# Feed-forward stage of a gated cross-attention block: order of two ScalarE and two GpSimd operations, waits by halves, and more slots and banks

### What is the reference?

```
def activation_quant(x):                 # int8, one scale a row
    s = 127 / clip(max(abs(x), axis=-1), 1e-5)
    return clip(round(x * s), -128, 127) / s
def bit_linear(x, w): return activation_quant(x) @ weight_quant(w).T     # w: -1, 0, 1
h = silu(bit_linear(x, w_gate)) * bit_linear(x, w_up)    # 512 -> 2048
h = ln_weight * (h * rsqrt(mean(h * h) + 1e-6))
return bit_linear(h, w_down)                             # 2048 -> 512
x = x + tanh(g_ffn) * ffn(layernorm(x))
```

### Which lines change?

On ScalarE `hidden_int` moves from behind chunk 3's silu to directly behind `hidden_round`. On GpSimd `hidden_rstd` moves ahead of `weighted` of chunk 0. The down projection waits for each transposed half by a semaphore of its own instead of for both. `sg` and `hf` have a slot for each of the four chunks instead of two; the up product has four banks of PSUM instead of two, the down product two instead of one. VectorE's order and SyncE's order stay as they are.

```diff
-        sg = sb("sg", [P, 2, CH], F32)
-        hf = sb("hf", [P, 2, CH], F32)
+        sg = sb("sg", [P, NC, CH], F32)
+        hf = sb("hf", [P, NC, CH], F32)
...
-        Gp, Up, Yp = ps[0:2], ps[2:4], ps[6]
+        Gp, Up, Yp = ps[0:2], ps[2:6], ps[6:8]
...
+        hT_in = [sem(f"hT_in{half}") for half in range(2)]
...
-                    sp.dma_start_transpose(hT[...], hq[...]).then_inc(hT_in, 16)
+                    sp.dma_start_transpose(hT[...], hq[...]).then_inc(hT_in[half], 16)
...
             # GpSimd
             def step(t, i, has=(1, 1, 1, 1, 1)):
+                if last:
+                    hidden_rstd(t - 1, 1 - i)
                 if now:
                     weighted(t, i, 0)
-                if last:
-                    hidden_rstd(t - 1, 1 - i)
...
             # ScalarE
             def hidden_int(t, i):
                 wait(act, hs_done["round"], t + 1)
-                wait(act, hT_in, 32 * (t - 1))
                 for half in range(2):
+                    wait(act, hT_in[half], 16 * (t - 1))
...
             def silu(t, i, c):
                 n = NC * t + c
                 wait(act, g_done, n + 1)
-                wait(act, h_done, n - 1)
+                wait(act, h_done, n - NC + 1)
...
                 if last:
                     hidden_round(t - 1, 1 - i)
+                    hidden_int(t - 1, 1 - i)
                 if now:
                     square(t, i, 1)
                     silu(t, i, 3)
-                if last:
-                    hidden_int(t - 1, 1 - i)
-                if now:
                     square(t, i, 2)
...
             # VectorE, hidden
-                wait(dve, z_done, n - 1)
-                wait(dve, sq_done, n - 1)
+                wait(dve, z_done, n - NC + 1)
+                wait(dve, sq_done, n - NC + 1)
...
             # TensorE
-                for w, bank, gone, done in ((wgT, Gp, silu_done, g_done), (wuT, Up, h_done, u_done)):
-                    wait(pe, gone, n - 1)
+                for w, bank, gone, count, done in ((wgT, Gp[c % 2], silu_done, n - 1, g_done), (wuT, Up[c], h_done, n - NC + 1, u_done)):
+                    wait(pe, gone, count)
...
-            def down(t):
-                wait(pe, y_out, t)
-                wait(pe, hT_in, 32 * (t + 1))
+            def down(t, i):
+                wait(pe, y_out, t - 1)
                 for k in range(KI):
-                    last = nc.tensor.matmul(Yp[:, :], hT[:, k, :], wdT[:, k, :], start=(k == 0), stop=(k == KI - 1))
+                    if k % (KI // 2) == 0:
+                        wait(pe, hT_in[k // (KI // 2)], 16 * (t + 1))
+                    last = nc.tensor.matmul(Yp[i][:, :], hT[:, k, :], wdT[:, k, :], start=(k == 0), stop=(k == KI - 1))
```

More of the change, by code:

```diff
@@ L1024, in feed_forward @@
         hs_done = {n: sem(f"h_{n}") for n in ("max", "sum", "veps", "rstd", "allmax", "clip", "inv", "scale", "dq", "round", "int")}
-        hT_in, y_done, y_out, stored = (sem(n) for n in ("hT_in", "fy_done", "fy_out", "stored"))
+        y_done, y_out, stored = (sem(n) for n in ("fy_done", "fy_out", "stored"))
+        hT_in = [sem(f"hT_in{half}") for half in range(2)]
         block = ctx.enter_context(nc.Block())
@@ L1083, in turn_h @@
                     wait(sp, hs_done["int"], 2 * t + half + 1)
-                    sp.dma_start_transpose(hT[:, half * 8:half * 8 + 8, :], hq[:, i, half * I // 2:(half + 1) * I // 2]).then_inc(hT_in, 16)
+                    sp.dma_start_transpose(hT[:, half * 8:half * 8 + 8, :], hq[:, i, half * I // 2:(half + 1) * I // 2]).then_inc(hT_in[half], 16)
             turn_x(0, 0)
@@ L1128, in weighted @@
                     wait(pool, hs_done["int"], 2 * (t - 1))
-                nc.gpsimd.tensor_tensor(z[:, i, c * CH:(c + 1) * CH], hf[:, c % 2, :], lnw[:, c * CH:(c + 1) * CH], ALU.mult).then_inc(z_done, 1)
+                nc.gpsimd.tensor_tensor(z[:, i, c * CH:(c + 1) * CH], hf[:, c, :], lnw[:, c * CH:(c + 1) * CH], ALU.mult).then_inc(z_done, 1)
             def step(t, i, has=(1, 1, 1, 1, 1)):
                 x2, x1_, now, last, _ = has
+                if last:
+                    hidden_rstd(t - 1, 1 - i)
                 if now:
                     weighted(t, i, 0)
-                if last:
-                    hidden_rstd(t - 1, 1 - i)
                 if x2:
@@ L1168, in square @@
                 wait(act, sq_done, n - 1)
-                nc.scalar.activation(junk[:, c % 2, :], hf[:, c % 2, :], ACT.Square, accum_out=hst[:, i, 4 + c:5 + c]).then_inc(sq_done, 1)
+                nc.scalar.activation(junk[:, c % 2, :], hf[:, c, :], ACT.Square, accum_out=hst[:, i, 4 + c:5 + c]).then_inc(sq_done, 1)
             def hidden_int(t, i):
                 wait(act, hs_done["round"], t + 1)
-                wait(act, hT_in, 32 * (t - 1))
                 for half in range(2):
+                    wait(act, hT_in[half], 16 * (t - 1))
                     cols = slice(half * I // 2, (half + 1) * I // 2)
@@ L1180, in silu @@
                 wait(act, g_done, n + 1)
-                wait(act, h_done, n - 1)
+                wait(act, h_done, n - NC + 1)
                 if c == 0:
                     wait(act, xs_done["dq"], 2 * t + 2)
-                nc.scalar.activation(sg[:, c % 2, :], Gp[c % 2][:, :], ACT.Silu, scale=xdq[:, i, 0:1]).then_inc(silu_done, 1)
+                nc.scalar.activation(sg[:, c, :], Gp[c % 2][:, :], ACT.Silu, scale=xdq[:, i, 0:1]).then_inc(silu_done, 1)
             def step(t, i, has=(1, 1, 1, 1, 1)):
@@ L1258, in hidden @@
                 wait(dve, u_done, n + 1)
-                wait(dve, z_done, n - 1)
-                wait(dve, sq_done, n - 1)
-                nc.vector.scalar_tensor_tensor(hf[:, c % 2, :], Up[c % 2][:, :], xdq[:, i, 1:2], sg[:, c % 2, :],
+                wait(dve, z_done, n - NC + 1)
+                wait(dve, sq_done, n - NC + 1)
+                nc.vector.scalar_tensor_tensor(hf[:, c, :], Up[c][:, :], xdq[:, i, 1:2], sg[:, c, :],
                                                ALU.mult, ALU.mult).then_inc(h_done, 1)
@@ L1297, in result @@
                 wait(dve, y_done, t + 1)
-                nc.vector.scalar_tensor_tensor(slot, Yp[:, :], hst[:, i, 15:16], slot, ALU.mult, ALU.add).then_inc(y_out, 1)
+                nc.vector.scalar_tensor_tensor(slot, Yp[i][:, :], hst[:, i, 15:16], slot, ALU.mult, ALU.add).then_inc(y_out, 1)
             def step(t, i, has=(1, 1, 1, 1, 1)):
@@ L1352, in gate_up @@
                     wait(pe, xT_in[i], x_landed(t, i))
-                for w, bank, gone, done in ((wgT, Gp, silu_done, g_done), (wuT, Up, h_done, u_done)):
-                    wait(pe, gone, n - 1)
+                for w, bank, gone, count, done in ((wgT, Gp[c % 2], silu_done, n - 1, g_done), (wuT, Up[c], h_done, n - NC + 1, u_done)):
+                    wait(pe, gone, count)
                     for k in range(KD):
-                        last = nc.tensor.matmul(bank[c % 2][:, :], xT[:, i, k, :], w[:, k, c * CH:(c + 1) * CH], start=(k == 0), stop=(k == KD - 1))
+                        last = nc.tensor.matmul(bank[:, :], xT[:, i, k, :], w[:, k, c * CH:(c + 1) * CH], start=(k == 0), stop=(k == KD - 1))
                     last.then_inc(done, 1)
-            def down(t):
-                wait(pe, y_out, t)
-                wait(pe, hT_in, 32 * (t + 1))
+            def down(t, i):
+                wait(pe, y_out, t - 1)
                 for k in range(KI):
-                    last = nc.tensor.matmul(Yp[:, :], hT[:, k, :], wdT[:, k, :], start=(k == 0), stop=(k == KI - 1))
+                    if k % (KI // 2) == 0:
+                        wait(pe, hT_in[k // (KI // 2)], 16 * (t + 1))
+                    last = nc.tensor.matmul(Yp[i][:, :], hT[:, k, :], wdT[:, k, :], start=(k == 0), stop=(k == KI - 1))
                 last.then_inc(y_done, 1)
@@ L1376, in step @@
                 if last2:
-                    down(t - 2)
+                    down(t - 2, i)
                 if now:
```

### What did one profiled run look like?

How to read it: one execution, slowest core, us unless ns; L and a number is a source line. 1 busy time by engine, 2 the same in 40 slices (tenths; PEclk the granted TensorE clock), 3 DMA queues, 4 the chain that set the end, 5 groups by cost and what they waited for, 6 DMA issues and landing times. The chain is left out here.

```text
span 2193.2 us, 38794 instructions
## 1 busy us (share of the span) xinstructions
PE 2037.8 (93%) x13792; PEld 1345.5 (61%) x13824; DVE 1524.6 (70%) x3902; ACT 997.9 (46%) x2288; POOL 337.7 (15%) x388
## 2 busy tenths in 40 slices
PE   1389999999999999999999999999999959999997
PEld 0156777777777777777777777777777733333332
DVE  2577666666667676677777777777666648888884
ACT  4544344343343343443433434334333327777775
POOL 0000000000000000000000000000000017777774
PEclk9699999999999999999999999999999979999999
DMA  7433344444433444354544444554442443444443
GB/s 264 144 95 59 73 93 91 90 92 90 101 83 97 83 97 87 92 115 101 126 102 116 107 107 113 113 111 104 80 101 59 104 128 68 99 108 103 105 96 79
DMA packets 522964, 223.53 MB, mean 102 GB/s; under 512 B 469936, under 2 KB 474032, under 8 KB 522672
## 3 DMA queue, kind: packets, MB, share of 16 engines
q1 hardware_dynamic: 522800, 221.36, 43.6%
HBM read 87.03 MB, written 23.07 MB: 50 GB/s over the span
## 5 line engine op out<-in xcount | busy, mean ns | idle before, releaser
L546 ACT ACTIVATE QK<-ps 128x512 f16<-128x512 f32 x256 | 152.9, 597 | 967.3 <-PE ps L877 967.3
L888 PE MATMUL ps<-w_v,xcT 128*128 128x512 f16 x1536 | 377.1, 383 | 71.3 <-DVE w_v L691 48.5
L877 PE MATMUL ps<-xcT,w_q 128*128 128x256 f16 x3072 | 378.5, 273 | 20.7 <-DVE w_q L691 20.7
L877 PE MATMUL ps<-xcT,w_k 128*128 128x256 f16 x3072 | 377.8, 273 | 0.0
L923 PE MATMUL ps<-w_o,OT 128*128 128x512 f16 x1536 | 375.9, 381 | 0.0
L877 PEld LDWEIGHTS ps<-xcT,w_q 128*128 128x128 f16 x3072 | 301.1, 98 | 110.8 <-DVE w_q L691 21.2
L877 PEld LDWEIGHTS ps<-xcT,w_k 128*128 128x128 f16 x3072 | 300.9, 98 | 35.1
L777 DVE SCALAR_TENSOR_TENSOR QK<-ps,QK 128x512 f16<-128x512 f32 x256 | 176.8, 691 | 194.7 <-ACT QK L546 194.7
L554 ACT ACTIVATE Pf<-ps,nb_,bscl 128x256 f32<-128x256 f32 x512 | 283.6, 562 | 40.6 <-DVE nb_ L757 40.2
L888 PEld LDWEIGHTS ps<-w_v,xcT 128*128 128x128 f16 x1536 | 149.8, 99 | 208.6 <-issue 69.2
L923 PEld LDWEIGHTS ps<-w_o,OT 128*128 128x128 f16 x1536 | 151.0, 98 | 180.6 <-issue 3.5
(11 more groups left out here) (107 smaller groups left out, 1870.0 us busy)
## 6 DMA issues: line engine op xcount, KB each, us to landing
xraw<-in_x_dram SPq DMA_DIRECT2D x16, 512.0 KB, 4.2
craw<-in_ctx_dram SPq DMA_DIRECT2D x16, 512.0 KB, 3.8
VO<-in_L_xattn_Wo_dram SPq DMA_DIRECT2D x8, 1024.0 KB, 6.1
resid<-in_x_dram SPq DMA_DIRECT2D x16, 512.0 KB, 4.2
PT<-Ps SPq DMA_TRANSPOSE x512, 2.5
x<-resid SPq DMA_DIRECT2D x16, 512.0 KB, 3.0
VO<-in_L_ffn_w_gate_dram SPq DMA_DIRECT2D x32, 256.0 KB, 3.0
VO<-in_L_ffn_w_up_dram SPq DMA_DIRECT2D x32, 256.0 KB, 2.9
```

Source lines behind the costliest of these rows:

```text
L877: done = nc.tensor.matmul(QKp[i % 2][:, side * S:(side + 1) * S], w[:, pw, kt, i * P:(i + 1) * P], xcT[:, par, side, pm, kt, :], start=(kt ...
L888: done = nc.tensor.matmul(bank[:, :], xcT[:, par, 1, pm, kt, t * P:(t + 1) * P], w_view["v"][:, pw, kt, group * 512:(group + 1) * 512], st ...
```

### What were the times without the change?

| what | us |
|---|---|
| time, median of 3 runs (2192.42 to 2196.92) | 2195.45 |
| the profiled execution: its time | 2194.96 |
| its span | 2193.2 |
| TensorE busy from 1900 to 2000 us | 95.04 of 100 |
| VectorE, ScalarE, GpSimd busy in the same 100 us | 82.64, 75.74, 72.88 |
| 16 matmuls of one down projection at full clock | 3.63 |

### What happened to the run time?

Slower: a run takes 2.0% more time than it did.

| | us |
|---|---|
| before, median of 5 runs (2192.07 to 2196.92) | 2194.64 |
| changed, median of 5 runs (2233.27 to 2240.97) | 2238.43 |
| the changed kernel's profiled execution: time | 2233.27 |
| its span | 2231.4 |

The ratio is 1.0196, with an interval of 1.018 to 1.0211: the change makes the kernel 2% slower. The profile puts the lengthening in the feed-forward stage. These are the lines of the changed kernel that answer to the earlier trace rows, ScalarE in the timeline of 1950 to 1982 us: rounding, integers, chunk 3's silu, next rounding.

A forecast was written before the change was run, and what follows sets the result against it. The prediction took a VectorE and GpSimd cycle through the scale as the bound, with TensorE behind it. 2195.5 + 43.5 for 29 lengthened periods - 2 at the end = 2237 us; it predicted 2236, between 2210 and 2250.

The forecast's parts named there:

- What drives the period: Feed-forward stage: VectorE and GpSimd close the 11.51 us cycle through the scale; TensorE, at 10.9 us, comes behind and has slack.
- the rival that TensorE's waits drive it: Feed-forward stage: removing TensorE's bank and transposed-row waits cuts the period from 11.51 to 10.9 us, time 2177; faster 0.12.
- The integers (the magic number taken off again) ahead of chunk 3's silu: ScalarE: silu starts 4.7 us behind the rounding instead of 2.62, so VectorE's product waits, plus 0.95 us a tile.
- The power first on GpSimd: GpSimd: 0.57 us of power ahead of chunk 0's weighting pushes weighting, maximum and scale back by about 0.55 us.
- The sum: Feed-forward stage: both moves add 1.5 us a tile, a period of 13.0 us, 43.5 us over 29 periods.
- The end: Last two down projections: starting on the first transposed half saves some 1.3 us each; with shifted integers, 2 us off.

### Why was the prediction right?

The forecast was 2236 us, 2210 to 2250, slower; measured 2238.43. The main cause: each tile of the feed-forward stage waits for the scale of the hidden rows of the tile before, and so the stage is a repeating cycle that closes over this scale; both moved operations came to lie on it. The period of the cycle went from 11.51 to 12.98 us. With the integers put back alone the kernel took 2207.9 us, with the power put back alone 2221.38, with both put back 2192.49, where the kernel before took 2194.99. The mechanism was forecast and not only the number. That the two numbers lie 2 us apart is in part luck, as the changed kernel's own runs lie up to 7.7 us apart.

- **What drives the period.** The forecast said VectorE and GpSimd, not TensorE, though TensorE is busy 95 of 100 us. The runs bear that out: with the new slots, banks and half waits alone the period stayed at 11.51 us, and the kernel took 2192.49 us, not the 2177 us of the rival that TensorE's waits drive it. TensorE does run close behind: three stretches of 3.63 us are 10.9 of the 11.51 us. The Trainium skill, "Perfetto Trace Analysis", Identifying the Most-Contended Engine, says that matmul busy time is no good measure of how near TensorE is to its limit, and takes the share of peak arithmetic and the weight loads' busy time instead. The trace agrees that busy time misleads: with the buffers it fell from 95.04 to 91.77 of 100 us at the same count of matmuls. The weight loads, busy 38.4 of 100 us before, do not show here how little room there was. The same page says under Optimization Strategy that a gap which repeats on the engine that should be saturated can mean too little buffer space; here more buffers moved TensorE's gaps and left the period as it was.
- **The integers (the magic number taken off again) ahead of chunk 3's silu.** Forecast: the silu starts 4.7 us behind the rounding, and VectorE's product waits for it, plus 0.95 us. Measured: 4.73 us, a wait of 0.99 us at the product. With the power put back, this move alone gives a period of 12.46 us, plus 0.95. The silu came 2.11 us later; it had been done 1.21 us before the product needed it, so only the rest counts. The forecast took the product's place, 4.50 us behind the rounding, as it was measured; what held it there was VectorE's own list and its waits for GpSimd.
- **The power first on GpSimd.** Forecast: plus 0.55 us, since it used to run beside chunk 0's maximum. Measured with the integers put back: 12.02 us, plus 0.51. Moved forward, the power is ready sooner, but it was not what the scale waited for: VectorE's order had chunk 0's maximum ahead of the scale, and that needs GpSimd's weighting, which the power now delays. With the maximum moved behind chunk 2's product, the period fell from 12.98 to 11.23 us and the kernel took 2180.41 us, less than before the change.
- **The sum.** Over both put back, the power costs 15.4 us, the integers 28.9, together 44.3; the kernel with both costs 45.9. They add because they lie one behind the other on one cycle. 29 periods of 1.51 us measured are 43.75 us; forecast 43.5.
- **The end.** Forecast 2 us off, of which 1.3 us for each of the last two down projections from starting on the first transposed half. Measured 1.58 us off from the thirtieth of the 32 roundings on. The last projection did start 3.32 us behind the issue of its transposes instead of 4.55, and the one before it 3.34 instead of 4.56: 1.2 us each. In pieces the rest is less tidy than forecast: the last two intervals between roundings grew by 1.63 and 0.73 us, by the same delays, and from the last rounding to the end it took 15.05 instead of 19.0 us. Of these 3.9 us, 2.65 come from the last pair of transposes being issued 3.25 instead of 5.90 us behind the rounding. Before, they had to wait until the projection before had ended; that part was not in the forecast in this form.
- **Not settled.** How much of the 0.14% that slots, banks and half waits gain comes from which of them; they were run together. The profiles show no gain in the 29 periods (332.70 against 332.57 us) and 2.7 us behind them, where the half waits act. The kernel with the maximum moved and both moves put back wasn't run, so it isn't known whether the moves help or hurt there. At 11.23 us there is little left above TensorE's 10.9 us.

### What carries over to other kernels?

In a software pipeline with a fixed order on each engine, find the cycle first: start at an operation that recurs (here the scale), follow what each step waited for until you are back at it, and sum to the period. A change can move the cycle to another path: what was slack before counts only until it is used up. An operation put earlier helps only if its result is what ends a wait, and it delays everything behind it on its engine; look at both before moving it, and look at the order of the engine that consumes it as well. When buffers are added and an engine's waits only change their place while the period stays, that engine's waits are not what sets the pace.

### What did the hardware show beyond that?

TensorE's clock. In the changed kernel the granted clock is 0.95 from 1900 to 2000 us, in the kernel before 1.00. Stretches of the changed kernel (us; then busy time of each engine; PEclk is the granted clock):

```profile
1953.60:1956.00 2.40, 2.39 (x6) 0.88 (x7) 2.35 (x4) 2.14 (x6) 1.58 (x2) 0.50 1.01 246
...
1958.60:1962.00 3.40, 3.40 (x17) 1.57 (x16) 2.08 (x10) 0.92 (x2) 1.62 (x3) 1.00 0.48 116
...
1966.60:1970.00 3.40, 3.40 (x16) 1.57 (x17) 3.21 (x7) 3.40 (x9) 2.42 (x3) 1.00 0.72 175
```

And TensorE's timeline, three tiles in a row, the 16 matmuls that follow the wait for chunk 3's silu:

```profile
1953.61 5.19 PE L1355 MATMUL fps<-w_v,xT 128*128 128x512 bf16 x16 [2.46 <-ACT sg L1185]
...
1966.59 3.63 PE L1355 MATMUL fps<-w_v,xT 128*128 128x512 bf16 x16 [0.89 <-ACT sg L1185]
...
1979.58 5.31 PE L1355 MATMUL fps<-w_v,xT 128*128 128x512 bf16 x16 [2.45 <-ACT sg L1185]
```

Around 6 of the 9 waits of about 2.45 us that end between 1910 and 2090 us the clock fell to 0.50, that is 1.2 GHz, late in the wait or in the matmuls behind it, and the 16 matmuls took 5.11 to 5.31 us; behind the other three they took 3.63, at 2.4 GHz. After shorter waits the clock stayed up: with the power put back TensorE waited 1.92 us in the steady tiles, and the granted clock was 1.00 from 1830 to 2150 us. The Trainium skill, "TensorE: Matmul & The Clock Gate", What's actually happening, gives these two as the states of the clock, 1.2 GHz and 2.4 GHz; the rows agree.

The slow stretches cost nothing here: the tile with 5.19 us and the next one both took 12.98 us from rounding to rounding, since the wait that followed shrank from 2.45 to 0.89 us. Nor does the clock explain the kernels that were slower with one move kept: with the integers put back and with the power put back it was 1.00 from 1900 to 2100 us. An engine off the cycle can even lose its clock without the time showing it, so a fallen clock is not by itself a cause.
